# Expert tiles' first product in three rounded products instead of one of full 32-bit

### What does this kernel compute?

```python
scores = sigmoid(xf @ gate_w + bias)              # 4096 tokens, 8 experts
top_scores, top_idx = top_k(scores, 2)
w = zeros((T, E)).at[arange(T)[:, None], top_idx].add(top_scores / (sum(top_scores) + 1e-6))
up = einsum('th,ehi->tei', xf, up_w) + up_b       # h = 128, i = 512: the first product
hact = gelu(up, approximate=False)
eo = einsum('tei,eih->teh', hact, down_w) + down_b   # the second product
combined = einsum('teh,te->th', eo * 0.1, w)
out = shared + combined                           # then divided by its largest magnitude
```

### What was edited?

A tile's rows and first weights are each split into a rounded high part and a low part, which is the 32-bit value less the high part, stored in the rounded type. `up` becomes three matmuls that add up in PSUM: high by high, low weights by high rows, high weights by low rows. VectorE makes both parts of the rows and the high part of the weights, GpSimd the low part of the weights, a tile ahead. In the fixed order the rows are transposed one block earlier than before. The planner's estimates for the stages change with it.

```diff
-    "gelu": ("ACT", 0.58, "gelu"), "t_up": ("PE", 0.43, None), "t_gelu": ("ACT", 0.4, "gelu"), "t_down": ("PE", 0.43, None),
-    "t_ev": ("DVE", 0.36, None), "xt": ("PE", 0.22, None), "xs": ("DVE", 0.36, None), "store_rows": ("POOL", 0.55, None),
+    "gelu": ("ACT", 0.58, "gelu"), "t_up": ("PE", 0.33, None), "t_gelu": ("ACT", 0.4, "gelu"), "t_down": ("PE", 0.43, None),
+    "t_ev": ("DVE", 0.36, None), "xt": ("PE", 0.22, None), "xs": ("DVE", 0.75, None), "wsh": ("DVE", 0.5, None), "wsl": ("POOL", 1.22, None), "store_rows": ("POOL", 0.55, None),
...
-    GF, WTS, XS = Ring(range(6)), Ring(range(2)), Ring(range(2))
+    GF, WTS, XS, WS2 = Ring(range(6)), Ring(range(2)), Ring(range(2)), Ring(range(2))
...
+    def tile_weights(t):
+        yield stage("wsh", t, takes=[(WS2, "ws", (t,), ("up", "t", t, 3))], after=[("fetch", t)] + ([("wsh", t - 1)] if t else []))
+        yield stage("wsl", t)
+
     def tile_up(t):
         for k in range(4):
             yield stage("up", "t", t, k, takes=[(RR, "up", ("t", t, k), ("gelu", "t", t, k)), (GF, "gf", ("t", t, k), ("down", "t", t, k))],
-                        after=[("xs", t), ("plan_bias", 0)] + ([("up", "t", t - 1, 3)] if t else []))
+                        after=[("xs", t), ("wsl", t), ("plan_bias", 0)] + ([("up", "t", t - 1, 3)] if t else []))
 
...
-        jobs += [(0.0, j) for j in (tile_rows(t), tile_up(t), gelu("t", t), tile_down(t))]
+        jobs += [(0.0, j) for j in (tile_rows(t), tile_weights(t), tile_up(t), gelu("t", t), tile_down(t))]
...
+    def weights_in(t):
+        take(WS2, "ws", t, end=("up", "t", t, 3))
+        put("wsh", t)
+        put("wsl", t)
+
+    weights_in(N1)
     rows_in(N1)
     blocks = [(t, k) for t in range(N1, NT) for k in range(4)]
...
-            if k == 2 and t + 1 < NT:
+            if k == 0 and t + 1 < NT:
+                weights_in(t + 1)
+            if k == 1 and t + 1 < NT:
                 rows_in(t + 1)
...
-    XS = [sb(f"XS{k}", [128, TR], where=moe) for k in range(2)]
+    XH, XL = ([sb(f"{n}{k}", [128, TR], R, where=moe) for k in range(2)] for n in ("XH", "XL"))
+    WH, WO = ([sb(f"{n}{k}", [128, FF], R, where=moe) for k in range(2)] for n in ("WH", "WO"))
...
+                w.wait_ge(*at("w_hi", u))
+                w.wait_ge(*at("w_lo", u))
                 w.wait_ge(*at("xs", u))
-                pe.matmul(bk[:, 0:TR], WU[u % NF][:, f], XS[slot["xs", u]][:, :], start=True, stop=True).then_inc(sems["up"], 1)
+                xh, xl = (a[slot["xs", u]][:, :] for a in (XH, XL))
+                wh, wo_ = (a[slot["ws", u]][:, f] for a in (WH, WO))
+                pe.matmul(bk[:, 0:TR], wh, xh, start=True, stop=False)
+                pe.matmul(bk[:, 0:TR], wo_, xh, start=False, stop=False)
+                pe.matmul(bk[:, 0:TR], wh, xl, start=False, stop=True).then_inc(sems["up"], 1)
...
-            dve.tensor_copy(XS[slot["xs", t]][:, :], bank("xt", t)[:, 0:TR]).then_inc(sems["xs"], 1)
+            h, a = XH[slot["xs", t]], bank("xt", t)[:, 0:TR]
+            n = own(dve.tensor_copy(h[:, :], a))
+            w.wait_ge(*n)
+            dve.tensor_tensor(XL[slot["xs", t]][:, :], a, h[:, :].bitcast(F), ALU.subtract).then_inc(sems["xs"], 1)
+
+        def wsh(t):
+            w.wait_ge(*at(*att_done))
+            w.wait_ge(ld_t[t % NF], 48 * (t // NF + 1))
+            for e in prior["ws", t]:
+                w.wait_ge(*at(*e))
+            dve.tensor_copy(WH[slot["ws", t]][:, :], WU[t % NF][:, :]).then_inc(sems["w_hi"], 1)
...
+        def wsl(t):
+            w.wait_ge(ld_t[t % NF], 48 * (t // NF + 1))
+            w.wait_ge(*at("w_hi", t))
+            pool.tensor_tensor(WO[slot["ws", t]][:, :], WU[t % NF][:, :], WH[slot["ws", t]][:, :].bitcast(F), ALU.subtract
+                               ).then_inc(sems["w_lo"], 1)
```

More of the change, by code:

```diff
@@ L269 @@
     "pl_ei": "plan_tiles", "pl_ub": "plan_bias", "pl_ix": "plan_rows", "pl_w": "plan_rows",
-    "rw_tp": "rows", "rw": "rows", "xt_tp": "xt", "xs": "xs", "up": "up", "gelu": "gelu", "down": "down", "ev": "ev",
+    "rw_tp": "rows", "rw": "rows", "xt_tp": "xt", "xs": "xs", "w_hi": "wsh", "w_lo": "wsl", "up": "up", "gelu": "gelu", "down": "down", "ev": "ev",
     "cmb": "cmb", "fin": "fin1", "fin_bk": "fin2", "moe_x": "fin3", "cen": "lc",
@@ L1574, in vector @@
               "rtl": rtl, "rt_cmp": rt_cmp, "rt_tie": rt_tie, "rt_rank": rt_rank, "rt_sum": rt_sum,
-              "rt_out": rt_out, "dpd": dpd, "plan_tiles": plan_tiles, "plan_bias": plan_bias, "plan_rows": plan_rows, "xs": xs, "ev": ev,
+              "rt_out": rt_out, "dpd": dpd, "plan_tiles": plan_tiles, "plan_bias": plan_bias, "plan_rows": plan_rows, "xs": xs, "wsh": wsh, "ev": ev,
               "cmb": cmb, "fin1": fin1,
@@ L1905, in gpsimd @@
         zero = pool.to_reg(0.0)
-        do = {"ln_mod": ln_mod, "wq": wq, "pjl": pjl, "kzp": kzp, "causal": causal, "scatter": scatter, "store_rows": store_rows, "gather": gather,
+        do = {"ln_mod": ln_mod, "wq": wq, "pjl": pjl, "kzp": kzp, "causal": causal, "scatter": scatter, "wsl": wsl, "store_rows": store_rows, "gather": gather,
               "hy": hy, "mix0": mix0, "ux": ux}
```

### Where does the old version spend its time?

How to read it: one execution, slowest core, us unless ns; L and a number is a source line. 1 busy time by engine, 2 the same in 40 slices (tenths; PEclk the granted TensorE clock), 3 DMA queues, 4 the chain that set the end, 5 groups by cost and what they waited for, 6 DMA issues and landing times.

```text
span 849.6 us, 12452 instructions
## 1 busy us (share of the span) xinstructions
PE 769.2 (91%) x3726; PEld 468.9 (55%) x3726; DVE 481.8 (57%) x1862; ACT 485.2 (57%) x741; POOL 364.6 (43%) x540
## 2 busy tenths in 40 slices
PE   4989999999898798988999999996987899999995
PEld 4444355444454464555988899974654544444442
DVE  3498986679883767854353121212434379665472
ACT  2758666776568335545534555541756678872464
POOL 6336444454348457572541111134537263130273
PEclk9999997999999758989999999997989899999998
DMA  9990000000000000014874576511101010000003
GB/s 281 381 327 1 2 1 0 2 2 1 1 4 29 20 25 26 7 32 150 263 212 154 163 217 201 186 43 37 30 21 45 11 37 8 1 1 0 0 13 87
DMA packets 59711, 64.18 MB, mean 76 GB/s; under 512 B 6330, under 2 KB 42524, under 8 KB 59644
## 3 DMA queue, kind: packets, MB, share of 16 engines
q1 hardware_dynamic: 53266, 49.84, 18.7%
q0 software_dynamic: 6320, 13.53, 5.1%
q10 hardware_dynamic: 58, 0.02, 0.0%
HBM read 35.18 MB, written 28.18 MB: 75 GB/s over the span
## 4 chain that ended last, share of the span: by engine, by line
PE 65%; DVE 12%; issue 8%; POOL 6%; ACT 6%; another core or an unknown queue 1%; DMA 1%; POOLq 0%; SPq 0%; DVEq 0%; ACTq 0%
PE PS L1045 11%; PE PS L1034 8%; DVE JK L1237 5%; PE PS L908 3%; PE PS L1108 3%; PE PS L851 3%; PE PS L946 3%; PE PS L1115 3%; PE PS L1031 3%; PE PS L1101 3%; PE PS L857 3%; POOL expert_rows L1863 3%; PE PS L863 2%; PE PS L931 1%; PE PS L871 1%
## 5 line engine op out<-in xcount | busy, mean ns | idle before, releaser
L1237 DVE CUSTOM_DVE_ANT_0 JK<-PS,CM 128x256 bf16<-128x256 f32 (+1 forms) x512 | 148.0, 353 | 24.7 <-PE PS L908 22.3
L1717 ACT ACTIVATE GF<-PS,XN 128x256 f32<-128x256 f32 x156 | 73.8, 474 | 77.8 <-PE PS L1034 73.0
L908 PE MATMUL PS<-KZ,QS 128*128 128x512 f32 x192 | 91.3, 522 | 7.7 <-DVE MX L1237 5.4
L1045 PE MATMUL PS<-WD,GF 128*128 128x128 f32 x624 | 95.8, 277 | 1.0 <-ACT GF L1717 1.0
L1045 PEld LDWEIGHTS PS<-WD,GF 128*128 128x128 f32 x624 | 91.0, 193 | 10.5 <-ACT GF L1717 2.8
L1034 PE MATMUL PS<-XS,WU 128*128 128x256 f32 x312 | 94.5, 386 | 1.3 <-DVE XS L1461 0.8
L1817 POOL TENSOR_SCALAR H<-xc,MOD 128x256 f32<-128x256 f32 x56 | 33.0, 599 | 143.2 <-DVE xc L1206 143.0
L1671 ACT ACTIVATE PA<-PS 128x1024 f32<-128x1024 f32 x64 | 64.2, 1024 | 38.5 <-PE PS L931 37.2
L1854 POOL TENSOR_SCALAR_AFFINE_SELECT PA<-PA 128x256 f32<-128x256 f32 x128 | 51.4, 428 | 78.5 <-ACT PA L1671 77.2
L1863 POOL DMA_INDIRECT expert_rows<-five,IU x64 | 63.6, 994 | 35.4 <-DVE IU L1342 19.1
L1868 POOL DMA_DIRECT2D expert_out<-YT x39 | 21.5, 550 | 119.5 <-DVE YT L1472 118.2
(11 more groups left out here) (283 smaller groups left out, 1595.4 us busy)
## 6 DMA issues: line engine op xcount, KB each, us to landing
expert_rows<-five SPq DMA_DIRECT2D x16, 1024.0 KB, 12.9
WU<-in_L_ffn_up_w SPq DMA_DIRECT2D x39, 256.0 KB, 2.8
WD<-in_L_ffn_down_w SPq DMA_DIRECT2D x39, 256.0 KB, 3.1
XT<-expert_rows SPq DMA_DIRECT2D x39, 128.0 KB, 3.1
expert_out<-YT POOLq DMA_DIRECT2D x39, 128.0 KB
PA<-in_L_attn_x SPq DMA_DIRECT2D x8, 256.0 KB, 5.1
out<-yo SPq DMA_DIRECT2D x8, 256.0 KB, 2.3
expert_rows<-five,IU POOLq DMA_INDIRECT x64
```

The source lines that it names most:

```text
L908: pe.matmul(bk.rearrange("p (j n) -> p j n", n=wd), q, ks, start=True, stop=True).then_inc(sems["mx_mm"], 1)
L1045: m = pe.matmul(bk[:, b], g[:, b], wd[:, k, :], start=(k == 0 and t == 0), stop=(k == 3 and t == TB - 1 and kind == "t"))
L1237: m = dve.tensor_tensor_reduce(JK[n % 2][:, s], bk[:, s], CM[:, 256 - wd:256] if wd == 128 else CM[:, 0:256], -1.0, 3.0e38, ALU.add, ALU.m ...
L1717: act.activation(GF[slot["gf", kind, u, k]][:, 0:n], bank("up", kind, u, k)[:, 0:n], ACT.Gelu, bias=bias).then_inc(sems["gelu"], 1)
```

### What were the times without the change?

| what | value |
|---|---|
| median of 3 runs | 858.08 us (850.65 to 860.51) |
| the profiled execution | 851.38 us, span 849.6 us |
| TensorE matmul, busy | 769.2 us (91%) |
| VectorE, ScalarE, GpSimd, busy | 481.8, 485.2, 364.6 us |
| share of the chain that ended last: TensorE, VectorE | 65%, 12% |
| `up` of the tiles (L1034), 312 matmul records | 94.5 us busy, from 397.9 to 561.4 us |
| GpSimd subtraction of 128x512 into the rounded type (L1837), median | 1.27 us |
| GpSimd's store of a tile (L1868), mean from 540 to 562 us | 0.54 us |

### Faster or slower?

Run time went up by 1.5%.

The changed kernel took 868.2 us in the median of 10 runs, the kernel before 856.8 us in the same comparison: a ratio of 1.0146 (95% interval 1.0104 to 1.0189), slower by 1.5%, where 847 us had been forecast. The granted clock also varies from run to run in stages that no kernel here changes, so single profiles are compared by the length of the tiles' stage and not by their spans: outside that stage the seven profiles here take between 671.7 and 694.8 us, with the same matmuls in the same order.

The account below looks back on a forecast made before the run. TensorE was taken as the limit, busy 20.00 us from 520 to 540 at full clock. Savings of 0.095 or 0.065 us a block sum to 14.8 or 10 us; taking 12 gave 847 us, range 838 to 860.

Parts of the forecast that it names:

- what a block saves: In each tile's blocks, three rounded products replace the full product's 0.44 us, saving 0.065 to 0.095 us a block.
- all of it lies on the chain that sets the end: Over 39 tiles of 4 blocks, the whole saving of 10 to 14.8 us shortens the kernel; 12 taken.
- The fear that weight loads would not hide behind 256 columns: In each block, three products take 0.69 us, 0.25 more; kernel about 897 us; slower by over 1% had chance 0.12.
- VectorE's 2.1 us in a tile of 3.4: VectorE's second row pass, weight copy and two present copies take some 2.1 us per 3.4 us tile, done a tile ahead.
- a us or two: At the start, scatters share GpSimd with the new work, which may cost a us or two.

### Why was the prediction wrong?

The sum had two halves: what a block saves, and that all of it lies on the chain that sets the end. The first half was right, the second failed.

- **A block's saving: right.** Three rounded products in place of the full one were to save 0.065 to 0.095 us in each of a tile's four blocks. Measured: blocks of 0.80 us for 0.88. In the 22 tiles whose order is fixed this arrives: 77.0 us for 82.2. With three products in these tiles alone, and all else as before, they took 75.6 us and the kernel 0.9955 of the time before (0.9912 to 0.9998).
- **The fear that weight loads would not hide behind 256 columns: did not come true.** It was the only way in which the forecast saw a large loss, and it gave a loss of over 1% a chance of 0.12. Loads are listed with 0.19 us, and rounded products that follow each other start 0.12 us apart. The Trainium skill, "TensorE: Matmul & The Clock Gate", section "Wait — 56ns, not 53.3ns?", has matmuls back to back at full clock start N / 2.4 GHz apart and about 2.5 ns more; the estimate from it for 256 columns is 0.109 us, and this trace's 0.12 is near it.
- **"All of it lies on the chain that sets the end": the step that failed.** The forecast took the order of the work as given. But the first 17 tiles are placed by a greedy planner that reads the estimates which the diff changes (0.33 for 0.43 us, 0.75 for 0.36, two new stages), and it made another order. With that order and the old arithmetic, no added work at all, the kernel took 859.57 us (four runs) against 847.72, ratio 1.0152 (1.0082 to 1.0222). The new order is the main cause, and its cost is as large as the whole measured loss of 1.46%. Which of the estimates moved it was not tried.
- **What in the order costs.** The last matmuls of the shared expert on its first 512 tokens moved ahead by nine tiles, to 414.0 us, where the biases they read had only been issued at 411.6: TensorE waited 4.35 us. With these two loads issued earlier and nothing else changed the ratio is 1.0074, so this wait and what follows from it are about half of the loss. A second hole stands at 440 to 450 us, TensorE busy 4.09 of 10 us. There ScalarE sat idle for 4.69 us behind a release that the profile calls remote, some 3.7 of them after the product that it needed was done (440.03, start at 443.77); what it waited for stays open. The kernel with the same order and the full product has no such wait of ScalarE, and its TensorE is busy 16.71 us of 20 from 441.6 to 461.6 us, for 14.80 in the changed kernel. So how much of the second hole is the order's is not shown.
- **The clock multiplies a hole.** In the changed kernel, from 410 to 420 us TensorE was busy 5.96 us and the granted clock 0.64, and it was 0.85 in the next 10 us, with TensorE busy throughout. That is a mixture of the levels 1.2 and 2.4 GHz. With the bias loads issued earlier, the first 20 us of the stage had TensorE busy 19.42 us at 1.00, for 15.08 at 0.80. So the stage of the changed kernel has 164.5 us of busy TensorE, 0.8 more than before, although its products need some 12 us less at full clock. This agrees with the Trainium skill, "TensorE: Matmul & The Clock Gate", Part 1, by which the array's clock is throttled by default and released by activity.
- **The added work was costed by sums of busy time, and that hid a latency.** The forecast had VectorE's 2.1 us in a tile of 3.4 fit, with the work "done a tile ahead", and in the fixed order it does fit: VectorE is busy 10.20 of 20 us there. In the first 17 tiles the rows come out of the transpose only one block before they are used. The second pass of 0.42 us makes a tile there 3.96 us, against 3.73 before and 3.43 in the fixed order. With three products in all tiles and the old order this part took 91.0 us for 84.8, with 5.4 us of waits for the low part of the rows and 3.0 for that of the weights. So in single profiles the shorter product brought a loss in 17 of the 39 tiles, even without a new order. With the rows transposed a block earlier, tiles without router work among them fell to 3.45 us and the part to 87.2. Among the scatters GpSimd's part of the weights stood up to 4.80 us in its queue, and TensorE waited up to 1.89 us; the forecast had allowed a us or two for this.
- **The account.** In single profiles the tiles' stage grew by 13.9 us: the first part, 17 tiles, by 19.1, while the other 22 tiles fell by 5.2, at a granted clock of 0.98; with three products there alone, at a clock of 1.00, they had fallen by 6.6. Of the 19.1 the order alone gives 12.6. Splitting rows and weights in that order gives the other 6.5, where 5 were to be saved; 2.6 of them are TensorE's wait for the weights of tile 17, the first of these 22. Outside the stage the matmuls and their order are the same.

### What carries over to other kernels?

Where a program places work by estimated times, a diff that edits an estimate is an edit of the order: compare the two orders before summing durations, and look for data that is ready only by luck of the old order. Such a dependency (here a late load of 4.5 KB) belongs into the planner as an edge. Idle time of an engine does not show that one more pass fits; the time between a result and its use does.

### What did the runs show of the hardware that was not expected?

VectorE's copy of 128x512 weights takes 0.43 us alone and, in the changed kernel, up to 1.68 beside GpSimd's subtraction of the same size. From its timeline:

```profile
434.73 1.68 DVE L1490 CAST WH<-WU 128x512 fp32r<-128x512 f32 x1
434.83 1.28 POOL L1898 TENSOR_TENSOR WO<-WU,WH 128x512 fp32r<-128x512 f32 x1
```

The copy ended 0.30 us after GpSimd was done, and GpSimd's subtraction took no longer than alone. At the first tile of the fixed order the same happened:

```profile
499.58 1.28 POOL L1898 TENSOR_TENSOR WO<-WU,WH 128x512 fp32r<-128x512 f32 x1
499.77 1.38 DVE L1490 CAST WH<-WU 128x512 fp32r<-128x512 f32 x1
```

The Trainium skill, "SBUF — State Buffer", section "SBUF: two separate sides", states an exclusive lock on a port pair that the two engines share: whichever starts first has it for its whole instruction, and the other blocks fully. The traces agree with the blocking, with 1.68 and 1.38 us for 0.43. In the second case the copy is also the later of the two, by 0.19 us; in the first it is listed 0.10 us ahead of GpSimd and was blocked all the same, so a listed start does not tell which engine has the ports. In the rest of the fixed order the two do not meet.
